# Loading the next panel's owner number ahead of the wait for the narrowing products

### What is the reference?

```python
xn = layernorm(x)
attn = softmax(clip(clip(q @ k_rec.T * scale) * decay)) @ v_rec @ Wo
for e in range(8):                       # the part around the change
    cw = sum(topk_w * (topk_idx == e))   # weight of expert e for each token
    y = gelu(xn @ W1[e].T + b1[e]) @ W2[e].T + b2[e]
    out = out + cw[:, None] * y
x = x + attn + layernorm_affine(out + xn)
```

### Which lines change?

The load of the register moves out of `load_panel` to the top of the round, ahead of `add_bias` and so ahead of its wait for `y_psum`; the copy, its own waits and its place are as they were.

```diff
-            def load_panel(i):
-                e = v.value_load(owner[0:1, i:i + 1], min_val=0, max_val=EXPERTS - 1)
+            def load_panel(i, e):
                 if i >= 4:
                     v.wait_ge(y_read, i - 3)
                 else:
                     v.wait_ge(panel_ready, 2)
                 nc.vector.tensor_copy(panel[:, i % 4:i % 4 + 1, :], panels[:, bass.ds(e, 1), :]).then_inc(panel_ready, 1)
...
             for n in range(WORK):
+                if n + 2 < WORK:
+                    e = v.value_load(owner[0:1, n + 2:n + 3], min_val=0, max_val=EXPERTS - 1)
                 if n >= 2:
                     add_bias(n - 2)
                 if n + 2 < WORK:
-                    load_panel(n + 2)
+                    load_panel(n + 2, e)
```

### Where does the old version spend its time?

The page is one execution under the profiler, slowest core; times in us unless marked ns, Lnnn a source line. Parts: engine busy times, 40 slices in busy tenths (PEclk is TensorE's granted clock), DMA queues, the critical chain, the costliest instruction groups (busy, mean ns, idle before and its releaser), DMA issues.

```text
span 239.3 us, 4978 instructions
## 1 busy us (share of the span) xinstructions
PE 218.7 (91%) x1656; PEld 118.8 (50%) x1656; DVE 175.7 (73%) x408; ACT 195.5 (82%) x372; POOL 187.6 (78%) x201
## 2 busy tenths in 40 slices
PE   8989699999999999998999899999998999999971
PEld 3945579998999999984321111111111132131211
DVE  1778757868888687785667868677788786878653
ACT  2496789866666666678999899999999999999950
POOL 7660488898888766895999999999899999999700
PEclk9979999999999999999999999999999999999997
DMA  6998015681337746614960136611466001001011
GB/s 189 458 409 370 32 42 198 226 300 50 86 96 216 180 120 150 172 48 130 266 146 22 32 102 182 170 51 29 118 191 161 27 0 48 0 0 48 1 44 51
DMA packets 18765, 30.88 MB, mean 129 GB/s; under 512 B 3104, under 2 KB 15296, under 8 KB 18480
## 3 DMA queue, kind: packets, MB, share of 16 engines
q1 hardware_dynamic: 16128, 25.61, 32.8%
q0 software_dynamic: 2272, 4.66, 8.3%
q10 hardware_dynamic: 336, 0.25, 0.4%
HBM read 13.27 MB, written 4.65 MB: 75 GB/s over the span
## 4 chain that ended last, share of the span: by engine, by line
PE 50%; ACT 23%; issue 9%; DVE 9%; DMA 5%; POOL 2%; SPq 0%; POOLq 0%; DVEq 0%
ACT shared L1062 23%; PE ps L780 13%; PE ps L769 13%; PE ps L863 8%; PE ps L837 5%; DMA shared<-xn_scr,source_i 3%; DVE ps L1324 2%; PE ps L758 2%; DMA x_sb<-x_tiles 2%; DVE qT_sb L1341 2%; PE ps L874 2%; PE ps L680 1%; PE ps L700 1%; POOL x_sb L354 1%; PE ps L635 1%
## 5 line engine op out<-in xcount | busy, mean ns | idle before, releaser
L1062 ACT ACTIVATE shared<-ps 128x1024 f32<-128x1024 f32 x128 | 119.0, 1077 | 3.3 <-DVE ps L1324 2.9
L1324 DVE TENSOR_TENSOR ps<-ps,mend_sb 128x256 f32<-128x256 f32 (+1 forms) x128 | 69.5, 561 | 29.2 <-PE ps L837 27.5
L863 PE MATMUL ps<-shared,v_sb 128*18 128x512 f32 x512 | 67.4, 598 | 0.6 <-ACT shared L1062 0.6
L409 POOL DMA_INDIRECT shared<-xn_scr,source_i x39 | 48.1, 1234 | 23.2 <-DVE source_i L1163 10.2
L1025 ACT ACTIVATE shared<-ps,shared 128x128 f32<-128x128 f32 x156 | 44.5, 368 | 19.2 <-PE ps L769 18.2
L837 PE MATMUL ps<-stacked 64*128 64x512 bf16 x256 | 49.2, 386 | 8.8 <-ACT shared L1062 4.0
L837 PEld LDWEIGHTS ps<-stacked 64*128 64x128 bf16 x256 | 12.2, 93 | 77.3 <-ACT shared L1062 72.0
L1181 DVE COPY shared<-panels 128x1156 f32 x37 | 33.1, 898 | 12.2 <-DVE y_rows L1247 8.4
L769 PE MATMUL ps<-shared 128*128 128x128 f32 x312 | 41.4, 276 | 0.5 <-issue 0.5
L780 PE MATMUL ps<-shared 128*128 128x128 f32 x312 | 41.5, 276 | 0.0
L769 PEld LDWEIGHTS ps<-shared 128*128 128x128 f32 x312 | 38.2, 192 | 1.8 <-issue 1.2
(11 more groups left out here) (182 smaller groups left out, 242.0 us busy)
## 6 DMA issues: line engine op xcount, KB each, us to landing
panels<-weights SPq DMA_DIRECT2D x1, 4624.0 KB, 19.2
stacked<-parts SPq DMA_DIRECT2D x36, 128.0 KB, 3.4
stacked<-early SPq DMA_DIRECT2D x36, 128.0 KB
stacked<-stacked SPq DMA_DIRECT2D x4, 768.0 KB
y_scr<-y_rows SPq DMA_DIRECT2D x19, 128.0 KB
x_sb<-x_tiles SPq DMA_DIRECT2D x4, 256.0 KB, 4.7
xn_scr<-x_sb SPq DMA_DIRECT2D x2, 512.0 KB, 8.5
panels<-x_tiles SPq DMA_DIRECT2D x1, 1024.0 KB
```

What stands on the lines that cost most here:

```text
L409: nc.gpsimd.indirect_dma_start(x_rows[:, i % X_SLOTS, :], None, xn_scr, bass.IndirectOffsetOnAxis(ap=source_i[:, i:i + 1], axis=0)).then_i ...
L863: last = nc.tensor.matmul(ps[32 * g:32 * g + 2 * VW, out_bank(round), :], v_flat[:, at:at + 2 * VW], probs_fast[:, duo % DUO_SLOTS, g // 2 ...
L1062: nc.scalar.activation(probs_fast[:, duo % DUO_SLOTS, couple, :, :], ps[:, score_bank(n):score_bank(n) + 2, :], ACT.Exp).then_inc(fast_pro ...
L1324: nc.vector.tensor_tensor(both, both, mend_sb[:, mends].unsqueeze(1).to_broadcast([P, 2, mends.stop - mends.start]), ALU.mult).then_inc(fa ...
```

### How fast was the old version?

| | |
|---|---|
| time, median of 3 runs | 241.2 us (240.99 to 241.71) |
| profiled execution: span from first to last instruction | 239.3 us |
| profiled execution: its own time on the clock of the runs | not listed apart from the span |
| mean granted TensorE clock | 0.987 of full speed |
| busy: TensorE / VectorE / ScalarE / GpSimd | 218.7 / 175.7 / 195.5 / 187.6 us |
| expert loop | about 26 to 109 us of the span |

### What was predicted before the run?

TensorE was taken to set the pace in the expert loop, with none of the VectorE idle time saved on the path. The sum was 0 us, giving 241.1 us, no change, range 240.2 to 242.1 us.

### Did it help?

Change in run time: +0.54%.

The change made the kernel slower: 243.07 us median (242.27 to 243.41) against 241.71 us (240.99 to 241.82) of the kernel before, now over five runs instead of three, a ratio of 1.0054 with a 95% interval of 1.0034 to 1.0075. The medians lie 1.36 us apart, on a change that was forecast to do nothing.

The account below looks back on a forecast made before the run.

Parts of the forecast that it names:

- The copy should start some 0.4 us earlier: Panel copy behind the bias addition: with the number in hand, VectorE's 0.46 to 0.50 us idle mostly goes where it waits.
- Where it is behind, the load only changes its place: Rounds where VectorE is behind the products: the moved register load brings no earlier copy, and nothing lies on the path.
- the sum: Whole kernel: 0 us, with some tenths for shifted collisions of copies with the gathers' issue; chance of same 0.62.
- the bias addition still starts when the narrowing ends: Expert loop: the bias addition, which frees the output bank, keeps its start at the end of the narrowing products.
- the panel has 2.7 us of room: Copy of 77.64 ends at 78.40; its panel's widening starts at about 81.16, so the copy is off the path.
- The forecast way to a slower kernel: Ahead of TensorE's gather break: earlier copies lengthen four more gathers by 0.41 us each, giving 242.8 us; chance of slower 0.16.

### Why was the prediction wrong?

**The main cause.** In four of the 37 rounds the moved register load lies directly behind a wait of VectorE for its own norm result. There it runs with VectorE empty: 0.72 us pass between the end of the norm operation (57.79 us) and the bias addition (58.51 us). In those rounds VectorE is behind TensorE, so its bias additions, which free the output banks, and its panel copies come late, and TensorE stops for both: five tiles take 11.27 us instead of 9.63. With the load ahead in only those four rounds the kernel was as slow as with the whole change (243.34 us, ratio 1.0069, 1.0048 to 1.0089); with it ahead in all other rounds it lost nothing (0.9998, 0.9973 to 1.0023); with all loads moved and only VectorE's wait for its own norm results put later, at the operation that reads them, it lost nothing either (0.9996, 0.9970 to 1.0022). This is shown.

**"The copy should start some 0.4 us earlier": right.** Where VectorE waits for the products, the copy now follows the bias addition by 0.15 us instead of 0.50 (79.69 against 79.25 + 0.29 us), and the idle time ahead of all copies fell from 12.2 to 5.9 us.

**"Where it is behind, the load only changes its place", said of VectorE: the step that failed.** A place is not free: the sum put the new one at 0 us, and it cost 1.36 us in the medians. In the kernel before, the load stood behind the bias addition, and while VectorE ran that addition (0.29 us) its sequencer worked on the load; 0.46 us were left ahead of the copy, which nobody waited for. In the new place it hides behind whatever was started before it, and behind a wait for VectorE's own result nothing is running. The Trainium skill, "Advanced Engine Details and Errata", section "Sequencer Loop", says that engine instructions are pushed into a queue, while control instructions start executing in the sequencer's own code ("in ucode"). By that rule a load should cost nothing while queued work still runs in front of it; the traces agree: with the wait moved away the bias addition followed the norm operation at once (57.26 against 56.66 + 0.69 us), although the load stood between them.

**That the bias addition still starts when the narrowing ends, and that the panel has 2.7 us of room: wrong for these rounds.** The prediction read both from one round near 77 us, where VectorE had caught up. In the rounds of the norms it is a tile behind. The panel of tile 15 had 0.67 us of room before (60.70 to 61.37 us); after, TensorE's widening waited for it, as its copy ended at 62.89 us. In the kernel before, the bias addition of tile 13 ran from 63.27 to 63.56 us, and the narrowing of tile 15, which needs its bank, began at 64.16: 0.60 us of room, of which 0.15 us go to the hand-over (the addition of tile 13 ended at 66.50 us after, the narrowing began at 66.65). At tile 16 nothing was left even before: the addition of tile 14 ended at 66.06 us and the narrowing began at 66.20. From the addition of tile 10 to that of tile 13 VectorE took 6.22 us before (57.05 to 63.27) and 7.70 us after (58.51 to 66.21). To these 1.48 us come 0.68 us lost ahead of the addition of tile 10: it began 0.48 us behind the start of the narrowing of tile 11 before (57.05 - 56.57) and 1.16 us after (58.51 - 57.35). Together 2.16 us, less the 0.45 us of room that the hand-over leaves, make 1.71 us; TensorE's way from the narrowing of tile 11 to that of tile 15 grew by just that, from 7.59 to 9.30 us.

**From the rounds to the end.** Of the 1.64 us that the five tiles lost, 1.36 us are left in the medians. Two profiles with the same fall of the clock, the change and the kernel with all loads ahead but four, lie 57.35 - 57.22 = 0.13 us apart at tile 11 and 107.96 - 106.58 = 1.38 us apart at tile 36, the first tile narrowed behind the loop. So 1.25 us of the delay reach the end of the loop; some 0.4 us were taken up between tiles 16 and 36.

**The forecast way to a slower kernel: a near time for the wrong reason.** It gave 242.8 us, by gathers that collide with earlier copies. The gathers got shorter (1161 ns on the mean instead of 1234), and starting 33 of 37 copies earlier cost nothing. A collision does take part, the other way round, as a consequence of the lateness: one delayed copy met a GpSimd operation and took 1.48 us instead of 0.76. From one addition to the next the 1.48 us of VectorE are 0.32, 0.41 and 0.75 us. The first holds a bare load and no collision: some 0.63 us more ahead of the addition, 0.31 us less behind it. The second holds the collision and no bare load: a copy 0.72 us longer, 0.31 us less idle time ahead of it. The third holds a bare load (0.62 us more), a copy 0.23 us shorter, and 0.51 us idle ahead of that copy instead of 0.15. The cause of this last wait was not found; it stands in the two kernels with VectorE's wait moved as well, which lost nothing. A collision alone did no harm either: in the kernel that loads each number behind the copy of the round before, a copy in these rounds took 1.69 us beside the same GpSimd operation, and the five tiles took 9.53 us.

**The range.** 240.2 to 242.1 us was set around a sum of 0. It held collisions for uncertain and the order of VectorE's own queue for certain.

### What carries over to other kernels?

A register load costs by what stands in front of it in its own queue: right behind an instruction that is still running it is hidden, right behind a wait for the engine's own result it lies bare. So put it right behind a long instruction, and before moving it look at every round of the loop for own-result waits, not at a typical one. Room on the critical path is read in the round where the engine is furthest behind: for the panel 0.67 us there stood against 2.7 us in the round that was looked at.

### What did the runs show of the hardware?

A load of one register out of an on-chip tensor, with nothing to hide it, left VectorE idle for 0.66 to 0.75 us; its sequencer shows two main pieces of 0.30 and 0.18 us. Behind a running addition of 0.29 us, 0.46 us of it were left (57.80 against 57.05 + 0.29 us in the kernel before).

A copy of 128 x 1156 f32 that began at 61.41 us, inside a GpSimd operation on two SBUF tensors, ended 0.63 us after that operation, having taken 1.48 us in place of 0.76. GpSimd's timeline of the kernel after, then VectorE's:

```profile
61.10 1.16 POOL L384 TENSOR_TENSOR folded<-folded,parts 128x512 f32<-128x512 f32 x1
```

```profile
61.41 1.48 DVE L1180 COPY shared<-panels 128x1156 f32 x1
```

The Trainium skill, "SBUF — State Buffer", section "Who interferes with whom", says that VectorE's copies in a two-port mode and GpSimd share one pair of ports, and that whichever issues first keeps it for the whole instruction. This row agrees: the copy shows no sharing of speed, but a wait to the end of GpSimd's operation (62.26 us) and then 0.63 us, somewhat less than its usual 0.76.

TensorE's granted clock fell at the start of the loop in five of the eight profiles: all five of kernels that load ahead from the first rounds on (two of them of the change itself), and none of the other three. That is too few profiles to show whether earlier loads bring the fall. The loss does not hang on it: the kernel with the load ahead in all rounds but four had the fall and lost nothing, the one with the load ahead in those four alone had a full clock and lost as much as the change. In the profile of the change TensorE waited 2.39 us for its first gather, and the first eight widening products then took 1.92 us instead of 1.05, at a granted clock of 0.50 of full speed (31 to 33 us), the 1.2 GHz level. In the kernel with the load ahead in four rounds it waited 2.65 us for the same gather, and the clock stayed full. What decides it was not found.
